# Ring units multiplied in float32r, with W in two parts instead of three

## The diff under test

For the 30 units of the ring, ScalarE copies x into a new ring `x_ring` of three units as float32r, and TensorE multiplies from there. W is split into two float32r parts: the upper 12 mantissa bits by an AND on VectorE, copied by ScalarE, and the rest by one subtraction. A matmul of the ring then has 258 moving columns (two of ones) and 4-byte operands. The short, head and last tiles stay in bf16 with three parts (386 columns). The check of the ring's low halves is VectorE's alone (three quarters of it before). A slot of `xw` is free once VectorE has checked it and ScalarE has copied it; TensorE's use is no longer awaited there. TensorE's loop body holds three units (nine tiles) instead of six. The last unit is copied tile by tile, and the last W split is in bf16 into `parts_last`.

```diff
+SUM = 2
+HIGH_BITS = -(1 << 12)
+DEEP = 3
-    ONES = PARTS * L
-    N = ONES + 1
+    N = SUM + PARTS * L
+    NR = SUM + 2 * L
...
-        parts = sb("parts", [P, SLOTS, UNIT, N], BF16)
+        x_ring = sb("x_ring", [P, DEEP, UNIT, B], F32R)
+        parts = sb("parts", [P, DEEP, UNIT, NR], F32R)
+        parts_last = sb("parts_last", [P, UNIT, N], BF16)
...
                 if last_unit >= SLOTS:
-                    sp.wait_ge(products_done, used(last_unit - SLOTS))
                     sp.wait_ge(dve_checked, used(last_unit - SLOTS))
-                    sp.wait_ge(act_checked, used(last_unit - SLOTS))
+                    sp.wait_ge(x_ready, UNIT * (last_unit - SLOTS + 1))
...
+            def high_part(u, s, buf):
+                act.wait_ge(high_known, u + 1)
+                high = tiles(w_high[:, buf, :], UNIT).bitcast(F32)
+                return nc.scalar.activation(parts[:, s, :, SUM:SUM + L], high, ACT.Copy)
...
-            def unit(i, s):
+            def convert(i, s):
                 u = SLOTS * i + s
                 act.wait_ge(slot_in[UNIT * s + UNIT - 1], i + 1)
-                act.wait_ge(products_done, used(u + 1 - SLOTS))
-                split(unit_w(s), parts[:, (s + 1) % SLOTS, :, :], UNIT, (s + 1) % 2, unit_split(u + 1))
-                act.wait_ge(act_checked, used(u - 2))
-                low_sum(unit_x(s, DVE_WORDS), u + 2, (s + 1) % 2).then_inc(act_checked, 1)
+                act.wait_ge(products_done, used(u - DEEP))
+                nc.scalar.activation(x_ring[:, s % DEEP, :, :], unit_x(s), ACT.Copy).then_inc(x_ready, UNIT)
+
+            def convert_singly(i, s):
+                act.wait_ge(products_done, used(SLOTS * i + s - DEEP))
+                for j in range(UNIT):
+                    act.wait_ge(slot_in[UNIT * s + j], i + 1)
+                    nc.scalar.activation(x_ring[:, s % DEEP, j, :], unit_x(s)[:, j, :], ACT.Copy).then_inc(x_ready, 1)
+
+            def unit(i, s):
+                convert(i, s)
+                act.wait_ge(products_done, used(SLOTS * i + s + 1 - DEEP))
+                high_part(SLOTS * i + s + 1, (s + 1) % DEEP, (s + 1) % 2).then_inc(high_parts_done, 1)
...
             for s in range(SLOTS):
-                unit(ROUNDS - 1, s)
+                if s + 1 < SLOTS:
+                    unit(ROUNDS - 1, s)
+                else:
+                    convert_singly(ROUNDS - 1, s)
+                    split(unit_w(s), parts_last, UNIT, LAST_REST, LAST_SPLIT)
...
+            def high_of(words, buf):
+                nc.vector.tensor_scalar(tiles(w_high[:, buf, :], UNIT), words.bitcast(I32), HIGH_BITS, None,
+                                        ALU.bitwise_and).then_inc(high_known, 1)
+
+            def low_part(words, u, s, buf):
+                dve.wait_ge(high_known, u + 1)
+                high = tiles(w_high[:, buf, :], UNIT).bitcast(F32)
+                nc.vector.tensor_tensor(parts[:, s, :, SUM + L:NR], words, high,
+                                        ALU.subtract).then_inc(low_parts_done, 1)
...
             def unit(i, s):
                 u = SLOTS * i + s
                 dve.wait_ge(slot_in[UNIT * s + UNIT - 1], i + 1)
-                dve.wait_ge(top_parts_done, unit_split(u - 1))
-                rest(unit_w(s), UNIT, (s + 1) % 2)
-                dve.wait_ge(products_done, used(u + 1 - SLOTS))
-                lo(parts[:, (s + 1) % SLOTS, :, :], UNIT, (s + 1) % 2, unit_split(u + 1))
-                dve.wait_ge(dve_checked, used(u - 2))
-                low_sum(unit_x(s, 0, DVE_WORDS), u + 2, (s + 1) % 2).then_inc(dve_checked, 1)
+                dve.wait_ge(high_parts_done, high_parts(u - 1))
+                high_of(unit_w(s), (s + 1) % 2)
+                dve.wait_ge(products_done, used(u + 1 - DEEP))
+                low_part(unit_w(s), u + 1, (s + 1) % DEEP, (s + 1) % 2)
+                check_unit(i, s)
...
-            with pe.Fori(0, ROUNDS) as i:
-                for s in range(SLOTS):
-                    wait_split(unit_split(SLOTS * i + s))
+            with pe.Fori(0, UNITS // DEEP) as i:
+                for s in range(DEEP):
+                    u = DEEP * i + s
+                    pe.wait_ge(high_parts_done, high_parts(u))
+                    pe.wait_ge(low_parts_done, u + 1)
                     for j in range(UNIT):
-                        pe.wait_ge(slot_in[UNIT * s + j], i + 1)
-                        mm = multiply(top(unit_x(s))[:, j, :], parts[:, s, j, :])
+                        pe.wait_ge(x_ready, UNIT * u + j + 1)
+                        mm = multiply(x_ring[:, s, j, :], parts[:, s, j, :])
                     mm.then_inc(products_done, 1)
```

More of the change, by code:

```diff
@@ L7 @@
 F32 = mybir.dt.float32
+F32R = mybir.dt.float32r
 BF16 = mybir.dt.bfloat16
@@ L70, in rec_kernel @@
     FIRST_TILE = [sum(PIECES[:k]) for k in range(len(PIECES))]
-    assert 0 < short <= P and N < 512 and sum(PIECES) == LOOP and SLOTS % 2 == 0
+    assert 0 < short <= P and N < 512 and sum(PIECES) == LOOP and SLOTS % 2 == 0 and SLOTS % DEEP == 0
     assert all(a % RING + n <= RING for a, n in zip(FIRST_TILE, PIECES))
@@ L94, in rec_kernel @@
         x_final = sb("x_final", [P, BANKS, LAST, P], F32)
-        w_rest = sb("w_rest", [P, 4, UNIT * L], F32)
+        w_rest = sb("w_rest", [P, 3, UNIT * L], F32)
+        w_high = sb("w_high", [P, 2, UNIT * L], I32)
         parts_head = sb("parts_head", [P, 1, N], BF16)
         parts_short = sb("parts_short", [P, 1, N], BF16)
-        parts = sb("parts", [P, SLOTS, UNIT, N], BF16)
+        x_ring = sb("x_ring", [P, DEEP, UNIT, B], F32R)
+        parts = sb("parts", [P, DEEP, UNIT, NR], F32R)
         parts_alone = sb("parts_alone", [P, ALONE, N], BF16)
+        parts_last = sb("parts_last", [P, UNIT, N], BF16)
         low_max = sb("low_max", [P, 2 * CHECKS], F32)
-        dve_out = sb("dve_out", [P, 2, UNIT * DVE_WORDS // 2], BF16)
+        dve_out = sb("dve_out", [P, 2, UNIT * B // 2], BF16)
         act_out = sb("act_out", [P, 2, 2 * LAST * P], BF16)
@@ L143, in rec_kernel @@
         ones_set = sem("ones_set")
+        high_known = sem("high_known")
+        high_parts_done = sem("high_parts_done")
+        low_parts_done = sem("low_parts_done")
+        x_ready = sem("x_ready")
         rest_done = sem("rest_done")
@@ L173, in rec_kernel, with high_parts @@
         block = ctx.enter_context(nc.Block())
[L178 to L184, removed]
+        SHORT_SPLIT, HEAD_SPLIT, LAST_SPLIT = 1, 2, 3
+        SHORT_REST, HEAD_REST, LAST_REST, ALONE_REST = 0, 1, 0, 2
+        def high_parts(u):
+            return u + 2
         w_head = xw_head[:, B:ROW]
@@ L191, in used @@
             return u + 7
+        EARLY_CHECKS = 6
         ALONE_SLOT = (FIRST_TILE[ALONE_BEHIND] + PIECES[ALONE_BEHIND] - 1) // UNIT % SLOTS
@@ L212, in _ @@
         def _(pool):
[L213 to L216, removed]
+            nc.gpsimd.memset(parts_head[:, :, 0:SUM], 1.0)
+            nc.gpsimd.memset(parts_short[:, :, 0:SUM], 1.0)
+            nc.gpsimd.memset(parts[:, :, :, 0:SUM].bitcast(F32), 1.0)
+            nc.gpsimd.memset(parts_alone[:, :, 0:SUM], 1.0)
+            nc.gpsimd.memset(parts_last[:, :, 0:SUM], 1.0)
             nc.gpsimd.memset(one[:, :], 1.0)
@@ L297, in top_part @@
             def top_part(words, parts, rows=P):
-                nc.scalar.activation(parts[0:rows, :, 0:L], top(words), ACT.Copy)
+                nc.scalar.activation(parts[0:rows, :, SUM:SUM + L], top(words), ACT.Copy)
             def mid_part(parts, n, buf, rows=P):
                 rest = top(tiles(w_rest[0:rows, buf, 0:n * L], n))
-                return nc.scalar.activation(parts[0:rows, :, L:2 * L], rest, ACT.Copy)
+                return nc.scalar.activation(parts[0:rows, :, SUM + L:SUM + 2 * L], rest, ACT.Copy)
             def split(words, parts, n, buf, count, rows=P):
@@ L317, in _ @@
             split(tiles(w_head, 1), parts_head, 1, HEAD_REST, HEAD_SPLIT)
-            split(tiles(w_unit_0, UNIT), parts[:, 0, :, :], UNIT, UNIT_0_REST, UNIT_0_SPLIT)
+            high_part(0, 0, 0).then_inc(high_parts_done, high_parts(0))
             act.wait_ge(ones_set, 1)
@@ L344, in check @@
                     act.wait_ge(final_in[k], 16)
-                act.wait_ge(act_checked, used(UNITS + c - 2))
+                act.wait_ge(act_checked, EARLY_CHECKS + c - 1)
                 low_sum(tiles(last_words(c)[:, dve_share(c):], 1), 2 + UNITS + c,
@@ L371, in lo_part @@
                 words = tiles(w_rest[0:rows, buf, 0:n * L], n)
-                return nc.vector.tensor_tensor(parts[0:rows, :, 2 * L:3 * L], words, top(words), ALU.subtract)
+                return nc.vector.tensor_tensor(parts[0:rows, :, SUM + 2 * L:SUM + 3 * L], words, top(words), ALU.subtract)
             def rest(words, n, buf, rows=P):
@@ L392, in _ @@
             lo(parts_head, 1, HEAD_REST, HEAD_SPLIT)
-            rest(tiles(w_unit_0, UNIT), UNIT, UNIT_0_REST)
-            lo(parts[:, 0, :, :], UNIT, UNIT_0_REST, UNIT_0_SPLIT)
```

(35 more changed lines are left out.)

## What the kernel has to compute

```python
def _L0_rec_ref(entity_idxs, W):
    entities = jnp.einsum('be,le->bl', entity_idxs, W)      # (1024, 12500) x (128, 12500)
    s = jnp.sum(entity_idxs, axis=1)
    s_safe = jnp.where(s != 0, s, 1.0)
    scale = jnp.where(s != 0, 1.0 / s_safe, 1.0)
    return entities * scale[:, None]
```

## Where the time went without the edit

| what | value |
|---|---|
| median time of 3 runs | 147.56 us |
| the profiled execution's own span | 145.9 us |
| TensorE matmuls busy | 133.3 us (91%) |
| VectorE busy | 82.7 us (57%) |
| ScalarE busy | 67.0 us (46%) |
| HBM read | 57.60 MB |
| DMA rate over the span | 399 GB/s |
| granted TensorE clock | full in every slice |

### Profiler output for the unedited kernel

How to read it: one execution, slowest core, us unless ns; L and a number is a source line. 1 busy time by engine, 2 the same in 40 slices (tenths; PEclk the granted TensorE clock), 3 DMA queues, 4 the chain that set the end, 5 groups by cost and what they waited for, 6 DMA issues and landing times.

```text
span 145.9 us, 2417 instructions
## 1 busy us (share of the span) xinstructions
PE 133.3 (91%) x785; PEld 76.3 (52%) x785; DVE 82.7 (57%) x159; ACT 67.0 (46%) x148; POOL 3.1 (2%) x14
## 2 busy tenths in 40 slices
PE   0599969969999999989999999999999999999990
PEld 0245535535556566545555565555655665555550
DVE  0346632609716596461479655566381836875794
ACT  3444531508604565251367533445361725655582
POOL 1000000000000000000000000000000000000070
PEclk9999999999999999999999999999999999999999
DMA  4999999999999999999999999999999999999923
GB/s 138 415 425 431 445 409 440 424 425 430 432 425 418 430 425 431 440 425 430 417 425 425 432 423 432 425 418 420 420 430 417 427 406 407 417 409 398 392 72 108
DMA packets 7447, 58.18 MB, mean 399 GB/s; under 512 B 830, under 2 KB 1726, under 8 KB 3986
## 3 DMA queue, kind: packets, MB, share of 16 engines
q1 hardware_dynamic: 7442, 58.13, 95.8%
HBM read 57.60 MB, written 0.52 MB: 398 GB/s over the span
## 4 chain that ended last, share of the span: by engine, by line
PE 56%; DMA 39%; SPq 1%; DVE 1%; issue 1%; POOLq 0%
PE acc L485 56%; DMA xw<-loop 39%; SPq L242 1%; DVE y_sum L436 0%; SPq L233 0%; SPq L234 0%; DVE any_low L464 0%; DVE row_sum L430 0%; PE acc L529 0%; DVE inexact L466 0%; DVE row_sum L433 0%; POOLq L223 0%; DVE y L459 0%
## 5 line engine op out<-in xcount | busy, mean ns | idle before, releaser
L485 PE MATMUL acc<-parts,xw 128*128 128x385 bf16 x720 | 120.1, 328 | 3.8 <-POOLq L223 3.3
L485 PEld LDWEIGHTS acc<-parts,xw 128*128 128x128 bf16 x720 | 69.3, 98 | 54.7 <-POOLq L223 6.5
L368 DVE TENSOR_TENSOR w_rest<-xw 128x384 f32<-128x384 f32 x30 | 16.7, 558 | 51.1 <-POOLq L223 51.1
L298 ACT ACTIVATE parts<-xw 128x384 bf16<-128x384 bf16 x30 | 15.7, 524 | 63.8 <-POOLq L223 63.8
L383 DVE SCALAR_TENSOR_TENSOR dve_out<-xw 128x1152 bf16<-128x1152 uint16 x30 | 40.6, 1352 | 0.0
L311 ACT ACTIVATE act_out<-xw 128x768 bf16<-128x768 uint16 x30 | 24.8, 827 | 0.0
L372 DVE TENSOR_TENSOR parts<-w_rest 128x384 bf16<-128x384 f32 x31 | 17.4, 561 | 2.9
L302 ACT ACTIVATE parts<-w_rest 128x384 bf16<-128x384 bf16 x31 | 16.3, 526 | 4.9 <-DVE w_rest L368 3.1
L485 PE MATMUL acc<-parts_short,xw_short 84*128 84x385 bf16 x8 | 2.7, 522 | 5.5 <-ACT parts_short L302 5.5
L311 ACT ACTIVATE act_out<-x_final 128x768 bf16<-128x768 uint16 (+3 forms) x6 | 4.7, 782 | 2.1 <-issue 2.0
L311 ACT ACTIVATION_READ_ACCUMULATOR act_out<-xw (+1 forms) x30 | 5.6, 186 | 0.0
(11 more groups left out here) (42 smaller groups left out, 17.0 us busy)
## 6 DMA issues: line engine op xcount, KB each, us to landing
xw<-loop SPq DMA_DIRECT2D x9, 2304.0 KB, 19.0
xw<-loop SPq DMA_DIRECT2D x10, 1728.0 KB, 19.2
xw<-loop SPq DMA_DIRECT2D x8, 1152.0 KB, 18.4
xw<-loop SPq DMA_DIRECT2D x8, 576.0 KB, 19.1
x_final<-ends SPq DMA_DIRECT2D x7, 384.0 KB, 15.4
xw_head<-ends SPq DMA_DIRECT2D x1, 768.0 KB, 5.1
out<-y SPq DMA_DIRECT2D x3, 128.0 KB, 1.7
xw_short<-ends SPq DMA_DIRECT2D x1, 378.0 KB
```

The source lines that it names most:

```text
L298: nc.scalar.activation(parts[0:rows, :, 0:L], top(words), ACT.Copy)
L368: return nc.vector.tensor_tensor(tiles(w_rest[0:rows, buf, 0:n * L], n), words, top(words), ALU.subtract)
L485: return nc.tensor.matmul(acc[:, b, 0:N], x, parts, start=first, stop=last)
```

## Expected

The prediction took full DMA engines and a gapless TensorE, ending 3.6 us behind the input, as the bounds. TensorE's end moving from 142.4 to 141.0 us, tail unchanged, gave 1.4 us less: 147.56 to 146.2 us, range 144.4 to 148.6.

## Measured

Change in run time: +2.0%.

The changed kernel is slower: a median of 150.60 us (150.49 to 150.95, 4 runs) against 147.51 us (147.37 to 147.81, 4 runs) for the kernel before, measured beside it. The ratio is 1.0203, 95% interval 1.0187 to 1.0219, so it is slower by about 2%. The forecast was 146.2 us.

A forecast was written before the change was run, and what follows sets the result against it.

The forecast's parts named there:

- The change moves no byte, and the input bounds the loop: Whole loop: DMA engines full from start to 138 us, so the change can win only part of TensorE's 3.6 us.
- ScalarE would take 3.2 us a unit and VectorE 2.9: Ring loop: both stay under the 4.1 us a unit's input takes, so the slots come free in time.
- A ring matmul would take 111 ns with its weight load hidden: Ring loop: 258 instead of 385 columns in one pass, 2.7 us for the 24 matmuls of a unit.
- TensorE's 3.6 us behind the input: End of kernel: TensorE ends at 142.4 us, 3.6 us behind the last input; only part of this can be won.
- The last ring tile was put at 131.0 us: End of input: x of the last six tiles, 3.15 MB, takes 7.8 us at 405 GB/s after that tile lands.
- The tail behind the last matmul: After TensorE's last matmul: the work there stays, so the matmuls' end at 141.0 instead of 142.4 us saves 1.4 us.
- the last tile's copy (1.0 us) and a W split: End of ring: copy and 1.05 us split end near 133.1 us, then 48 matmuls take 7.9 us to 141.0.
- The strongest way to a slower kernel: Ring matmuls: unhidden 4-byte weight loads make each some 200 ns, 720 take 144 us, kernel about 163; slower in all 0.30.
- The lesser one: Before the last 48 matmuls: TensorE, idle a third of the loop, loses full clock; no size given, slower in all 0.30.

## Afterwards

### Why the prediction was wrong

The main cause of the measured outcome: ScalarE's copy of x stands between the landing of the last ring units and their matmuls. In the changed kernel the x of the next to last unit was copied as a whole from 128.94 to 131.72 us; only then could TensorE begin the last 48 ring matmuls, which took to 137.62 us, and the matmuls of the last six tiles ended at 145.72 us, where they ended at 142.40 before. With that unit too copied tile by tile, and nothing else changed, the kernel took 149.28 us instead of 150.60. With all copies left out and every float32r matmul kept, it took 147.44 us (ratio 0.999 to the kernel before); with the copy put into the bf16 kernel, and VectorE's larger check with it, it took 152.87 us (1.0349). So the copy is the loss, and the 4-byte matmul is not.

Point by point:

- The change moves no byte, and the input bounds the loop. Right: the input ran at 429 GB/s from 20 to 40 us against 428, and at 401 against 400 from 132 to 138 us.
- ScalarE would take 3.2 us a unit and VectorE 2.9, both under the input's 4.1. Right: a copy took 2.78 us and the W part 0.51; VectorE's check took 1.75 and its two W steps 0.55 and 0.56. The Trainium skill's page "ScalarE: Activation LUTs", section "What ACT_TABLE_LOAD costs", gives 186 ns and 0.833 ns an element for an activation with immediate scale and bias, by which an estimate for 3072 elements is 2.75 us; the trace agrees with 2.775.
- A ring matmul would take 111 ns with its weight load hidden. A size that was off: the last 48 of them took 5.84 us (from 131.78 to 137.62), 121.7 ns each. The weight loads read 188 ns (the median) against 98 ns for the bf16 ones. On the 48 matmuls that set the end this is 0.5 us. Whether the weight load is what stretches the distance was not isolated. The Trainium skill's page "TensorE: Matmul & The Clock Gate", section "Weight-path perf modes — Fast Weight Load (FWL) and DoubleRow", says that fast weight load is on when the number of weights is 128 and the input type is not FP32; the trace, which shows these weights as f32, fits that with its longer loads.
- TensorE's 3.6 us behind the input were taken as slack to win. This step failed first. The last ring tile was put at 131.0 us, by working back from the bytes of the last x at 405 GB/s. The trace of the kernel before shows that VectorE could begin on it at 132.97 us, and that TensorE's weight loads for it waited 0.33 us for the same landing, though the matmuls, whose ends are modelled, look gapless there. Several transfers are under way at once (the groups of large ones took 15 to 19 us from issue to landing), so part of the last x came in before that tile was complete. An estimate from the rates: from 132.97 to 138 us 400 GB/s bring 2.0 MB, and 0.34 MB follow, so some 0.8 MB of the 3.15 had come already, which is the 2 us by which the step was off. From 132.97, one tile's matmuls (1.3 us) and the 48 last ones (8 us at an unchanged 165 ns) lead to the 142.4 us of the kernel before: there was next to nothing to win. With the copies left out and the float32r matmuls kept the kernel took 147.44 us against 147.63.
- The tail behind the last matmul was said to stay. It would not have stayed behind a TensorE that ends 1.4 us sooner, as VectorE's checks and sums behind the last landing set an end of their own. The chain of waits of the kernel without the copies goes over them, and not over TensorE:

```profile
123.49 15.13 DMA x_final<-ends
...
138.79 0.37 DVE dve_out L420 x2
139.16 0.27 DVE row_sum L477 x2
...
142.20 0.16 DVE row_sum L477
```

  In the kernel before, VectorE was busy in the same way from 138.84 to 142.39 us, and TensorE's last matmul ended at 142.40. The kernel without the copies had a span of 145.6 us against 145.9, and that is about all that a shorter TensorE could give here.
- The end was summed as the last tile's copy (1.0 us) and a W split. This step failed too, and it set the sign. It followed the last unit alone, which is copied tile by tile, and left out that the unit ahead of it is copied whole: its last tile landed at 128.89 us and its copy ended at 131.72, 2.8 us later; TensorE stood idle for 1.13 us until then, and both units' matmuls then waited in line. Copying the last two units tile by tile brought the kernel from a ratio of 1.0203 to 1.0125, the last four to 1.0078.
- The strongest way to a slower kernel was said to be a ring matmul of some 200 ns, with 163 us in all. It came out slower, but not that way: a ring matmul took 121.7 ns.
- The lesser one was a TensorE that loses its full clock before the last 48 matmuls. The clock did fall, in the loop, but not there: those matmuls ran at a granted clock of 1.00.

How the clock fell and what it cost is read from windows of the changed kernel, four of 2 us late in the loop (stretch, length, busy and count of TensorE, its weight loads, VectorE, ScalarE and GpSimd, clock, DMA share, GB/s):

```profile
114.00:116.00 2.00, 0.28 (x2) 0.29 (x3) 2.00 (x4) 2.00 (x3) 0.00 (x0) 1.00 1.02 429
116.00:118.00 2.00, 2.00 (x14) 2.00 (x14) 1.90 (x3) 2.00 (x2) 0.00 (x0) 0.67 1.03 433
118.00:120.00 2.00, 2.00 (x11) 2.00 (x11) 0.61 (x2) 1.15 (x2) 0.00 (x0) 0.50 0.96 394
120.00:122.00 2.00, 2.00 (x18) 2.00 (x17) 0.68 (x2) 0.73 (x1) 0.00 (x0) 0.98 1.04 406
```

TensorE was busy 0.28 us of the 2 us from 114, waiting for a copy; the granted clock then went to 0.67 and to 0.50, the lower of its two levels (1.2 GHz), and came back to 0.98. The timeline of TensorE has the matmuls of that stretch and the wait behind them:

```profile
115.72 7.53 PE L533 MATMUL acc<-parts,x_ring 128*128 128x258 f32 x48 [2.14 <-ACT x_ring L342]
124.10 1.10 PE L533 MATMUL acc<-parts,x_ring 128*128 128x258 f32 x7 [0.85 <-ACT x_ring L342]
```

The 48 matmuls took 7.53 us there instead of the 6.00 at full clock. TensorE was done with them before the next unit was ready: it waited 0.85 us for the next copy, and the chain of waits passes over that stretch as a transfer of 20.37 us. Earlier in the kernel a slow stretch does stand in that chain (48 matmuls in 7.52 us from 51.30 us, which held up VectorE and, through it, a transfer), but the last ring tile still landed only 0.2 us later than before (133.19 us against 132.97). So the lower clock cost the end at most these 0.2 us; with the copies left out the mean granted clock was 0.949, and the time was that of the kernel before, with 1.000. The Trainium skill's page "TensorE: Matmul & The Clock Gate", section "What's actually happening", puts the half rate down to an idle TensorE; the trace agrees, with 2.14 us of waiting ahead of the slow stretch.

### What to carry to other kernels

Where the input bounds the loop, a faster engine wins only what that engine does after the last landing, and only as long as no other engine ends just as late. Read from the trace when the last piece really lands (the first instruction that waits for it), not from bytes divided by a rate, and sum the path from there for every stage of the pipeline. A step put between landing and use can cost its whole grain at the end of the stream though its throughput fits, as the 2.8 us copy did here: make its grain small for the last few units, or keep it off them. And when an engine has lost load and the time has risen, ask first what the engine now waits for.

### What the runs showed of the hardware

- A float32r matmul with 128 rows and 258 columns came every 121.7 ns at full clock (48 in a row), against 165 ns for bf16 with 385 columns: 67% of the columns in 74% of the time. Its weight loads read 188 ns against 98 ns.
- ScalarE copied 3072 float32 words a partition in 2775 ns as float32r and in 2.75 to 2.77 us as bf16: the type that it wrote made no difference. Three copies of 1024 took 2.94 us in a row, 0.2 us more than one of 3072.
- The input kept 429 GB/s (from 20 to 40 us) though ScalarE and VectorE were busier by 39 and 11.5 us in all (105.8 against 67.0, 94.2 against 82.7).
